# A two-layer graph kernel: a node table of 64-float rows with plain scatters, and the sort's compares moved between layer 0's tiles

**Profiler page.** The page is one execution under the profiler, slowest core; times in us unless marked ns, Lnnn a source line. Parts: engine busy times, 40 slices in busy tenths (PEclk is TensorE's granted clock), DMA queues, the critical chain, the costliest instruction groups (busy, mean ns, idle before and its releaser), DMA issues.

```text
span 1419.5 us, 10031 instructions
## 1 busy us (share of the span) xinstructions
PE 531.3 (37%) x2732; PEld 449.8 (32%) x2732; DVE 752.6 (53%) x1626; ACT 342.1 (24%) x1247; POOL 1087.7 (77%) x996
## 2 busy tenths in 40 slices
PE   1599999999011000000043434441331331331200
PEld 0388888888010000000033333331331331321200
DVE  6789999998888810000277776545135135135000
ACT  3645454551333300000022222212112112112000
POOL 6777777778888888887777777777777777777775
PEclk9999999999555555555555555555555555555555
DMA  3333341322222222224166663110110110110100
GB/s 89 106 88 91 98 124 39 101 35 9 9 9 9 16 15 9 9 9 66 36 185 187 180 192 104 41 40 12 41 40 12 41 40 13 41 40 12 39 12 10
DMA packets 62416, 79.80 MB, mean 56 GB/s; under 512 B 43572, under 2 KB 57541, under 8 KB 60372
## 3 DMA queue, kind: packets, MB, share of 16 engines
q1 hardware_dynamic: 6788, 49.61, 12.1%
q0 software_dynamic: 53552, 15.87, 11.5%
q10 hardware_dynamic: 2016, 13.65, 2.4%
HBM read 46.16 MB, written 49.28 MB: 67 GB/s over the span
## 4 chain that ended last, share of the span: by engine, by line
POOL 41%; issue 13%; DMA 0%; POOLq 0%
POOL arena L637 26%; POOL out_dram L645 13%; POOL nodes L617 1%; DMA nodes<-carry,idx_carry 0%; POOLq L151 0%; POOL end_state L666 0%; POOL out_dram L670 0%; POOL end_row L653 0%; POOLq L633 0%; POOLq L642 0%; POOLq L665 0%; POOLq L649 0%
## 5 line engine op out<-in xcount | busy, mean ns | idle before, releaser
L617 POOL DMA_INDIRECT nodes<-rows,idx_dst x196 | 309.8, 1580 | 68.4 <-issue 59.5
L606 POOL DMA_INDIRECT rows<-in_x_dram,idx_src x196 | 207.2, 1057 | 68.0 <-issue 61.1
L645 POOL DMA_INDIRECT out_dram<-rows,idx_out x196 | 191.0, 974 | 59.7 <-issue 59.7
L637 POOL DMA_INDIRECT arena<-nodes,idx_src x196 | 185.7, 947 | 63.5 <-issue 61.7
L637 POOL DMA_INDIRECT arena<-nodes,idx_dst_s x196 | 185.0, 944 | 59.7 <-issue 59.7
L1380 DVE TENSOR_REDUCE lsum<-arena 128x28 f32<-128x896 f32 x14 | 15.2, 1084 | 377.0 <-DMA arena<-nodes,idx_dst_s 377.0
L881 PE MATMUL psM<-w2p,arena 65*128 65x384 f32 x392 | 170.7, 523 | 34.0 <-DVE prods L1209 17.5
L944 PE MATMUL psR<-ident,arena 128*128 128x128 f32 x56 | 19.0, 442 | 388.7 <-DVE arena L1396 388.7
L892 PEld LDWEIGHTS psR<-prods,ident 128*128 128x128 f32 x896 | 125.1, 197 | 38.3 <-issue 2.6
L944 PEld LDWEIGHTS psR<-ident,arena 128*128 128x128 f32 x56 | 10.7, 251 | 390.7 <-issue 208.6
L892 PE MATMUL psR<-prods,ident 128*128 128x112 f32 x896 | 123.8, 278 | 0.5 <-DVE prods L1215 0.5
(11 more groups left out here) (216 smaller groups left out, 1273.7 us busy)
## 6 DMA issues: line engine op xcount, KB each, us to landing
states<-hd ACTq DMA_DIRECT2D x14, 952.0 KB, 3.9
nodes<-in_x_dram SPq DMA_DIRECT2D x5, 2500.0 KB, 10.3
prods<-nodes SPq DMA_DIRECT2D x10, 1250.0 KB, 7.8
out_dram<-prods SPq DMA_DIRECT2D x10, 1250.0 KB, 7.7
arena<-dist_row SPq DMA_DIRECT2D x14, 448.0 KB, 4.7
rows<-in_x_dram,idx_src POOLq DMA_INDIRECT x196
nodes<-in_x_dram SPq DMA_DIRECT2D x1, 3136.0 KB, 13.8
nodes<-rows,idx_dst POOLq DMA_INDIRECT x196, 3.0
```

Of the source, the lines that this page charges most:

```text
L606: pool.indirect_dma_start(x_src[:, c], None, x, bass.IndirectOffsetOnAxis(ap=idx_src[:, c:c + 1], axis=0)).then_inc(x_in[n % 2], DMA)
L617: pool.indirect_dma_start(nodes1, bass.IndirectOffsetOnAxis(ap=idx_dst[:, c:c + 1], axis=0), rows[:, c], None, compute_op=ALU.add).then_in ...
L637: pool.indirect_dma_start(lring[:, b, k * GROUP + t], None, nodes1, bass.IndirectOffsetOnAxis(ap=idx[:, c:c + 1], axis=0)).then_inc(l_in[b ...
L645: pool.indirect_dma_start(out, bass.IndirectOffsetOnAxis(ap=idx_out[:, c:c + 1], axis=0), rows[:, c], None, bounds_check=bound, oob_is_err ...
```

**Timings so far.**

| what | value |
|---|---|
| time, median of 3 (lowest to highest) | 1422.26 us (1421.07 to 1423.88) |
| the profiled execution: its time, its span | 1421.32 us, 1419.5 us |
| busy: POOL, DVE, PE, ACT | 1087.7, 752.6, 531.3, 342.1 us |
| 60 to 300 us (layer 0): PE, DVE, ACT, POOL busy of 240 us | 240.0, 224.7, 119.0, 179.5 us |
| 380 to 450 us (sort): PE, DVE, ACT, POOL busy of 70 us | 11.2, 56.5, 22.8, 58.4 us |
| 500 to 680 us: DVE, POOL busy of 180 us | 6.2, 146.3 us |
| 780 to 880 us (layer 1, rows to `out`): DVE, POOL busy of 100 us | 74.9, 73.9 us |
| DVE: 101 compares and 14 turns, 356 to 494 us | waits for PE's turns 17.7 us |
| POOL: 392 gathers of layer 1 from `nodes1` | 0.947 and 0.944 us mean, 391 waits "issue" 121.5 us |

**Reference program.**

```
h = relu(layernorm(x))
R = relu(edge_weight[:, None] @ w1 + b1) @ w2 + b2        # (E, 384)
msg = products of R, spherical harmonics of edge_attr_3 and h[src]   # (E, 32)
x = x + zeros.at[dst].add(msg)
h = relu(layernorm(x))
e = leaky_relu(a_src(h)[:, src] + a_dst(h)[:, dst] + fc_b)
att = softmax of e over the edges with the same src
x = x + mean over heads of segment_sum(att * hp[:, dst], src) + bias
```

**Patch.** The table becomes rows of 64 floats: the first 32 are the node's row of `x`, the second 32 are zero at first. Layer 0's sums are written into the second half by a scatter that does not add; a column that is not the last of its `dst` gets an index out of bounds and is left out. The carry still adds. Layer 1 gathers 64 floats for an edge and adds the halves on DVE. `x` gets into the table by way of SBUF, in 26 tiles, each loaded (128 B runs) beside zeros and stored (up to 8 KB a partition). On the way to `out` DVE adds the halves and then the bias, three tiles a chunk in nine chunks. The 101 compares that lay behind layer 0 stand between its tiles, one step a tile, and each turn has three tiles of room.

```diff
+TILE_ROWS = 32
+FILL_TILES = 3
+FILL_CHUNKS = -(-len(TILES) // FILL_TILES)
+PUT_LAG = 9
+TURN_SLOTS = 3
+TURN_LEAD = 5
-TURN_SLOTS = 1
-PUT_LAG = 6
...
+        halves1 = nc.dram_tensor("halves1", [2 * NODES + SLOTS, FEAT], F32).ap()
+        nodes1 = halves1.rearrange("(n two) f -> n (two f)", two=2)
...
-            pool.wait_ge(copied, (COPY_PARTS + 1) * DMA)
+            for b in range(2):
+                pool.wait_ge(tile_out[b], DMA * len(TILES) // 2)
+            pool.wait_ge(dumps_in, DMA)
...
-                    pool.indirect_dma_start(nodes1, bass.IndirectOffsetOnAxis(ap=idx_dst[:, c:c + 1], axis=0),
-                                            rows[:, c], None, compute_op=ALU.add).then_inc(rows_out[n % 2], DMA)
+                    pool.indirect_dma_start(halves1, bass.IndirectOffsetOnAxis(ap=idx_dst[:, c:c + 1], axis=0),
+                                            rows[:, c], None, bounds_check=half_bound, oob_is_err=False
+                                            ).then_inc(rows_out[n % 2], DMA)
...
                 if n >= 2:
-                    pool.wait_ge(l_centered, n - 1)
-                    pool.wait_ge(l_based, n - 1)
+                    pool.wait_ge(l_joined, n - 1)
...
                     if t < len(between) and between[t]:
                         between[t]()
+                    sort_slot(EARLY_SLOTS + n * GROUP + k)
...
-            for slot in range(EARLY_SLOTS, len(SORT_SLOTS)):
-                sort_slot(slot)
...
+            def fill_tile(m, bias_at):
+                if m < len(TILES):
+                    of = tile_rows(filled, m)
...
+                    dve.tensor_reduce(of, tile_rows(paired, m).rearrange("p r two f -> p r f two"), AX.X, ALU.add
+                                      ).then_inc(fill_joined, 1)
+                    dve.wait_ge(fill_joined, m + 1)
+                    TT(of, of, bc(bias_at[0:of.shape[0]], 1, of.shape[1]), ALU.add).then_inc(fill_added, 1)
...
-                dve.tensor_reduce(lsum[:, b], lring[:, b], AX.X, ALU.add).then_inc(l_summed, 1)
+                dve.tensor_reduce(joined_rows, lring[:, b].rearrange("p s (two f) -> p s f two", two=2), AX.X, ALU.add
+                                  ).then_inc(l_joined, 1)
+                dve.wait_ge(l_joined, n + 1)
+                dve.tensor_reduce(lsum[:, b], joined_rows, AX.X, ALU.add).then_inc(l_summed, 1)
```

More of the change, by code:

```diff
@@ L55 @@
 K_112I = -1 / 8
[L57 to L61, removed]
-TURN_SLOTS = 1
+SPAN = NODES // P
+TILE_ROWS = 32
+TILES = [(j, min(TILE_ROWS, SPAN - j)) for j in range(0, SPAN, TILE_ROWS)] + [(SPAN, 1)]
+FILL_TILES = 3
[3 more added lines that the diff above has]
+TURN_LEAD = 5
 EARLY_SLOTS = 19
-PUT_LAG = 6
 WIDE = HEADS * FEAT
@@ L145 @@
 SORT_SLOTS, COMPARE_SLOTS, TURN_AT = sort_slots()
-assert EARLY_SLOTS <= TURN_AT[0]
+assert len(SORT_SLOTS) <= EARLY_SLOTS + COLS and EARLY_SLOTS <= TURN_AT[0] and TURN_AT[-1] - EARLY_SLOTS + TURN_LEAD < COLS
 def graph_layers(nc, x, src, dst, attr, ew, w1, b1, w2, b2, w, fcw, fcb, bias, eye, posn, flips, out):
-    assert EDGES < SLOTS and CHUNKS * GROUP == COLS and CHUNKS % 2 == 0 and FILLS % 2 == 0 and FILLS // 2 <= FILL_CHUNKS < PUT_LAG < CHUNKS
+    assert EDGES < SLOTS and CHUNKS * GROUP == COLS and CHUNKS % 2 == 0 and FILL_CHUNKS <= PUT_LAG < CHUNKS
     with ExitStack() as ctx:
@@ L156, in sem @@
             return ctx.enter_context(nc.semaphore(name))
-        nodes1 = nc.dram_tensor("nodes1", [NODES + SLOTS, FEAT], F32).ap()
+        halves1 = nc.dram_tensor("halves1", [2 * NODES + SLOTS, FEAT], F32).ap()
+        nodes1 = halves1.rearrange("(n two) f -> n (two f)", two=2)
         key_pad = nc.dram_tensor("key_pad", [P * SORT_COLS + 1], F32).ap()
@@ L229, in __init__ @@
                     a.rearrange("p b (f t) -> p b f t", f=FEAT) for a in parts)
-        arena0 = sb("arena0", [P, 7504])
+        arena0 = sb("arena0", [P, 7520])
         carve = carver(arena0)
@@ L240, in graph_layers @@
         carve = carver(arena0)
-        lring = carve([2, 2 * GROUP, FEAT])
+        lring = carve([2, 2 * GROUP, 2 * FEAT])
         hT = carve([2, 2 * P])
@@ L259, in graph_layers @@
         lsq = carve([2 * GROUP, FEAT])
+        joined_rows = carve([2 * GROUP, FEAT])
         lh = carve([2, 2 * GROUP, FEAT])
@@ L268, in graph_layers @@
         record = prods[:, 0:RECORD * COLS].rearrange("p (c k) -> p c k", k=RECORD)
-        fill = prods[0:FILL_P, 0:2 * FILL_ROWS * FEAT].rearrange("p (b n) -> p b n", b=2)
+        filled = prods[:, 0:2 * TILE_ROWS * FEAT].rearrange("p (b r f) -> p b r f", b=2, f=FEAT)
+        paired = sb("paired", [P, 2, TILE_ROWS, 2, FEAT])
         mean = sb("mean", [P, 2, 2 * GROUP])
@@ L312, in graph_layers @@
         end_state = sb("end_state", [P, STATE])
-        end_row = sb("end_row", [P, FEAT])
+        end_row = sb("end_row", [P, 2, FEAT])
         whole = sb("whole", [P, WIDE])
         not_whole = sb("not_whole", [WIDE, P])
-        tails = sb("tails", [P, 3, WIDE])
+        carve = carver(prods[:, 2 * TILE_ROWS * FEAT:])
+        tails = carve([3, WIDE])
+        joint = carve([2, WIDE])
         links = sb("links", [WIDE, 3, P + 1])
@@ L321, in graph_layers @@
         meet = sb("meet", [P, 8, HEADS])
-        joint = sb("joint", [P, 2, WIDE])
         jointT = sb("jointT", [WIDE, P])
@@ L330, in graph_layers @@
         swaps = [psT[:, k * P:(k + 1) * P].bitcast(I32) for k in range(2)]
+        bias_mix = psR[:, 1, GROUP * FEAT:GROUP * FEAT + FEAT]
         lgts = psT[:, 320:448].rearrange("p (b c) -> p b c", b=2)
@@ L350, in graph_layers @@
         prefilled, ids_in, edges_in = map(sem, ("prefilled", "ids_in", "edges_in"))
-        sorters_in, weights_in, copied = map(sem, ("sorters_in", "weights_in", "copied"))
+        sorters_in, weights_in, dumps_in, zeroed = map(sem, ("sorters_in", "weights_in", "dumps_in", "zeroed"))
+        tile_in, tile_out = ([sem(f"{n}{b}") for b in range(2)] for n in ("tile_in", "tile_out"))
         floats, edge_vals = map(sem, ("floats", "edge_vals"))
@@ L383, in graph_layers @@
                   "l_normed"))
-        l_based, l_turned, l_hT, l_logits, l_biased = map(
-            sem, ("l_based", "l_turned", "l_hT", "l_logits", "l_biased"))
+        l_joined, l_turned, l_hT, l_logits, l_biased = map(
+            sem, ("l_joined", "l_turned", "l_hT", "l_logits", "l_biased"))
         fill_in = [sem("fill_in0"), sem("fill_in1")]
-        fill_added = sem("fill_added")
+        fill_joined, fill_added = sem("fill_joined"), sem("fill_added")
         fill_out = [sem("fill_out0"), sem("fill_out1")]
@@ L406, in windows, with node_rows, tile_rows @@
             return bass.AP(tensor=a.tensor, offset=start, ap=[[COLS, n], [1, COLS + 2]])
+        def node_rows(a, m):
+            j, n = TILES[m]
+            if j == SPAN:
+                return a[P * SPAN:NODES].rearrange("(p r) f -> p r f", r=1)
+            return a[0:P * SPAN].rearrange("(p r) f -> p r f", r=SPAN)[:, j:j + n]
+        def tile_rows(a, m):
+            j, n = TILES[m]
+            return a[0:NODES - P * SPAN if j == SPAN else P, m % 2, 0:n]
         def chunk_cols(n):
@@ L510, in dist_load, with pair_load @@
                              .partition_broadcast(HIDDEN)).then_inc(dist_bc[n % 2], DMA)
[L512 to L516, removed]
+            def pair_load(m):
+                if m >= 2:
+                    sp.wait_ge(tile_out[m % 2], DMA * (m // 2))
+                sp.dma_start(tile_rows(paired[:, :, :, 0], m), node_rows(x, m)).then_inc(tile_in[m % 2], DMA)
@@ new lines, in pair_store @@
+            def pair_store(m):
+                sp.wait_ge(tile_in[m % 2], DMA * (m // 2 + 1))
+                sp.dma_start(node_rows(nodes1, m), tile_rows(paired, m).rearrange("p r two f -> p r (two f)")
+                             ).then_inc(tile_out[m % 2], DMA)
+            sp.dma_start(halves1[2 * NODES:2 * NODES + SLOTS].rearrange("(a b) d -> a (b d)", a=784),
+                         x[0:SLOTS].rearrange("(a b) d -> a (b d)", a=784)).then_inc(dumps_in, DMA)
+            sp.wait_ge(zeroed, 1)
@@ L518, in _ @@
+            pair_load(0)
             for n in range(CHUNKS):
                 dist_load(n)
[L520 to L523, removed]
+                for m in range(len(TILES)):
+                    if m // 4 + 2 == n:
+                        if m + 1 < len(TILES):
+                            pair_load(m + 1)
+                        pair_store(m)
@@ L525, in _, with fill_load @@
             sp.wait_ge(sorting, SORT_STEPS)
             sorted_pairs(sorted_out, srcorder_in, key_ext[:], pay[:])
[L528 to L535, removed]
+            def fill_load(m):
+                if m >= 2:
+                    sp.wait_ge(fill_joined, m - 1)
+                sp.dma_start(tile_rows(paired, m).rearrange("p r two f -> p r (two f)"), node_rows(nodes1, m)
+                             ).then_inc(fill_in[m % 2], DMA)
@@ L536, in fill_store @@
+            def fill_store(m):
                 sp.wait_ge(fill_added, m + 1)
```

(101 more changed lines are left out.)

**Estimate beforehand.** POOL, issuing 981 indirect DMAs one behind the other, was taken to bound the kernel end to end. 1422 - 119 (plain scatters) - 7 (vanished wait) = 1296 us, plus 12 us for what comes back, gave 1308 us, range 1288 to 1350.

**Effect.** Faster: a run takes 6.9% less time than it did.

The kernel after takes 1326.24 us (median of 4, 1321.77 to 1327.11), the kernel before 1423.07 us beside it. The ratio is 0.9315, with a 95% interval of 0.9291 to 0.9339: 97 us less.

What follows compares the result with a forecast made beforehand.

Steps and rivals of the forecast that it cites:

- 0.61 us saved in each of 196 scatters, 119 us: Layer 0's sums: plain scatters take 0.974 us instead of 1.580, 0.61 us less, 196 times: 119 us, all on the path.
- the sort between the tiles: Layer 0: 101 compares push its end from about 353 to about 475 us; scatters stay just ungated.
- The tile copies beside the first gathers: Ahead of layer 0's scatters: tiles of `x`, loaded in 128 B runs, may slow the first gathers by some us.
- a wait that went away: Ahead of the first scatter: dump rows copied first remove most of the 8.9 us wait, counted as 7 us.
- Layer 1 was to lose a microsecond or two in each of nine chunks: Layer 1: DVE's joins and fills rise from 8.6 to some 12 us a chunk, each perhaps losing a microsecond or two.
- The rival in which the change is slower: Layer 0: PE's clock falls to 1.2 GHz, chunks take 45 us or more, kernel ends near 1460 us; chance of slower 0.04.
- the 12 us set aside: Added to 1296 us for what comes back, such as slower first gathers and layer 1's chunk losses.

**Why the prediction was right, and which of its terms were off.**

**The main cause is the one forecast: a scatter that does not add is shorter to issue.** GpSimd (POOL) issues 984 indirect DMAs one behind the other (the prediction counted 981) and bounds the kernel from end to end. The 196 scatters of layer 0's sums were busy for 309.8 us before and for 212.8 us after, 97.0 us less, against 97 us in the measured time (1423.07 to 1326.24 us). With the adding alone put back, the kernel took 1429.75 us and the scatters 317.0 us. With the adding alone taken from the kernel before, it took 1309.94 us and the scatters 198.6 us. The 64-float rows are only what makes a plain write possible; they save no time themselves. So plain scatters alone are worth 112 us. The rest of the change without the sort's move costs nothing on balance: with the sort put back behind layer 0 the kernel after took 1309.96 us, the same. The sort's move takes the other 16 us back.

**The term that was mis-sized: 0.61 us saved in each of 196 scatters, 119 us.** It took the mean of the adding scatters, 1.580 us, and for the plain one the mean of the scatters to `out`, 0.974 us. Those run in layer 1. Where DVE does not disturb, the two durations are 1.542 us (560 to 660 us, before) and 0.972 us (490 to 560 us, after), a difference of 0.57 us or 112 us in all. Then some 14 us come back. Most of the plain scatters run beside layer 0's tiles, most of the adding ones did not, and a POOL instruction is held there by DVE operations that read both inputs from SBUF. 9.5 of the 14 us belong to the next step: with the sort behind layer 0 again the scatters took 203.3 us and not 212.8. So the mean was 1.086 us and the term 97 us. The hold is shown by the kernel after with DVE's 28 additions of 128x1344 floats cut to one element: it took 1296.74 us, and the gathers of `x` and the scatters shrank by 30.1 us together.

**The step that failed: the sort between the tiles was priced only by what it does to layer 0's end.** The prediction had 101 compares at 0.99 us push that end from 353 to about 475 us, the scatters just not waiting for it. That came true: layer 0's last scan is at 474.5 us, and no scatter waited for it. (One pause of 1.67 us, at 460 us, stands with 1.66 us also where the sort is behind layer 0.) What it missed is what the compares between the tiles do to POOL, a term that it put at nothing. With the sort put back behind layer 0 and all else as after, the kernel took 1309.96 us, 16 us less. Counting as held what each gather of `x` and each scatter of sums takes beyond the shortest of its kind, POOL was held for 37.0 us in all, against 52.7. With only one sort step in seven put behind DVE's long addition instead of ahead of it, the kernel took 1313.39 us and the holds came to 40.1 us. It fits that compares directly ahead of the addition catch a DMA that would else be let through: of five that began 0.34 to 0.54 us ahead of an addition behind compares four took 2.74 us or more, and of six that began 0.35 to 0.59 us ahead with the compares moved none took over 1.43 us. That the chance of phase had no part in it is not shown. Compares alone hold little: beside the sort without layer 0 a scatter took 1.00 us in the mean, against 0.97. Nor was there anything to win: with the sort behind layer 0 the indices began to come at 508 us, and POOL asked for them at 556 us.

**The tile copies beside the first gathers, "some us".** The prediction took 7 us off for a wait that went away, and set those "some us" against it. The wait of 8.9 us did go. But the gathers of `x` took 7.6 us more busy time and 2.2 us more issue, and the first began 2.8 us later, so the scatters began at 293.6 us, 4.0 us later than before, and not at 285. Of the 7.6 us, 6.4 came from the sort: with the sort behind layer 0 the gathers took 208.4 us, against 207.2 us before the change, with the same tile copies beside them (DMA share 0.69 there from 60 to 300 us, 0.66 in the kernel after).

**Layer 1 was to lose a microsecond or two in each of nine chunks.** From its first gather to the last DMA it lost 3.2 us in all, and not to DVE. POOL makes three pauses there of 2.0, 2.0 and 3.0 us with nothing to wait for in the profile, where before it made one of 2.6 us; what it does in them no run here shows. Gathers of 256 B instead of 128 B took POOL the same 0.945 us, and the joins and fills on DVE fitted into the 35 us that a chunk's 28 gathers take.

**The rival in which the change is slower did not come.** It had PE's clock fall to half in layer 0. The granted clock there was 0.87 from 60 to 300 us, so some stretches ran at the lower of the two levels, where it had been 1.00. A chunk of layer 0 took 28 to 36 us while compares stood between its tiles, most about 31, against 21 before and the 45 of the rival. The table by stretches, of the kernel after (us, busy time and instructions of each engine, granted clock, DMA share, GB/s):

```profile
60.00:300.00 240.00, 208.55 (x949) 159.15 (x950) 228.83 (x666) 112.50 (x585) 185.50 (x167) 0.87 0.66 169
```

and of the kernel with the sort behind layer 0:

```profile
60.00:300.00 240.00, 237.77 (x1337) 192.15 (x1338) 225.40 (x518) 122.01 (x728) 185.02 (x172) 1.00 0.69 176
```

Behind the stretch and its length stand the busy times of PE, PE's weight loads, DVE, ACT and POOL, and then the clock. DVE is as full in either; in the kernel after it has the compares between, and PE does 949 matmuls in the time of 1337.

The forecast of 1308 us was 18 us low. That is close to the 16 us of the sort's move, but it is a sum of larger things that partly cancel. The stretch from the first scatter to layer 1 won 96 us and not 119, 23 us less. The scatters began 4 us later than before and not 7 us earlier, 11 us more. Against these stand 9 of the 12 us set aside, as layer 1 lost only 3, and 6 us won behind the last DMA, which the prediction did not have. That the 1308 us came so near is in part luck.

**What to carry to other kernels.**

Where GpSimd issues indirect DMAs without a pause, what counts is the time that each takes to issue: a scatter that adds cost 0.57 us more than a plain one here, and a table laid out so that it need not add was worth 112 us with the sort left where it was, 97 us with it moved, and its gathers of twice the bytes took POOL no longer. Work moved into a stretch of an engine off the path is not free for that alone: look at what the moved instructions share with the one that bounds. Before moving work forward, ask when its result is needed; here it had 48 us to spare where it stood.

**What the runs showed of the hardware that had not been expected.**

- An indirect DMA of GpSimd that begins ahead of a long DVE operation can still be held over the whole of it. In the kernel after one started at 89.58 us, the long addition on DVE 0.53 us later, at 90.11 us, and the DMA took 3.74 us where 0.94 is usual:

```profile
89.50 0.29 DVE L1166 TENSOR_TENSOR psT<-pairs 128x128 int32<-128x128 f32 x1
89.71 0.28 DVE L1167 TENSOR_TENSOR pairs<-pairs 128x128 f32<-128x128 f32 x1
89.90 0.28 DVE L1168 TENSOR_TENSOR pairs<-pairs 128x128 f32<-128x128 f32 x1
90.11 1.55 DVE L1257 TENSOR_TENSOR prods<-prods 128x1344 f32<-128x1344 f32 x1
...
92.83 0.49 DVE L1235 TENSOR_TENSOR arena<-arena 128x336 f32<-128x336 f32 x1
...
89.58 3.74 POOL L629 DMA_INDIRECT rows<-in_x_dram,idx_src  x1 [0.30 <-issue]
```

  A compare, whose operations read both inputs from SBUF, had begun on DVE 0.08 us ahead of the DMA. The Trainium skill (page "SBUF — State Buffer", section "SBUF: two separate sides") has whichever of the two starts first keep the SBUF ports that VectorE and GpSimd share for its whole instruction. This trace does not decide that, since DVE was in a row of such operations when the DMA began; the addition kept its usual 1.55 us.
- The hold ends at a fixed distance. With the sort behind layer 0, the last DMA that overlaps an addition ends 0.81 to 0.85 us behind the addition's end, in all 28 cases, also where DVE is idle for the 0.39 us directly behind the addition. In the kernel after it is so 21 times, and 7 times the DMA ends 1.65 to 1.69 us behind it.
- In steady layer 0 the hold repeats from chunk to chunk. With the sort behind layer 0, a DMA that starts 0.10 us behind the addition's start is held for 1.33 us, and one that starts 1.13 us behind it for 0.27 us, again and again. So the cost depends on how the two engines' periods fall together.
- The tiles' 128 B runs took the DMA engines' share to 0.93 from 100 to 160 us, yet with the same copies and the sort behind layer 0 the gathers of `x` took 1.063 us, and before the change 1.057 us: busy DMA engines cost GpSimd's issue next to nothing here.
